# Causal masking of the second attention on GpSimd: four heads in one operation in place of two

## What was changed

GpSimd masks four heads with one operation, at every fourth step, in place of two heads at every second step. It waits for the exponentials of all four heads, and TensorE's wait counts one mask for each group of four.

```diff
@@ mix
                 if part == 3:
-                    pe.wait_ge(masked, 2 * k + 2)
+                    pe.wait_ge(masked, k + 1)
@@ gpsimd
             def mask(i):
 
-                pool.wait_ge(t_read, units_through(i + 1))
-                if i % 4 == 0 and i >= RING:
+                pool.wait_ge(t_read, units_through(i + 3))
+                if i >= RING:
                     pool.wait_ge(mix_done, i // 4 - 2)
                 at = i % RING
-                pool.tensor_tensor(pM[:, at:at + 2, :, :], pT[:, at:at + 2, 0:4:3, :],
-                                   causal[:].unsqueeze(1).broadcast_to([P, 2, 2, P]), ALU.mult).then_inc(masked, 1)
+                pool.tensor_tensor(pM[:, at:at + 4, :, :], pT[:, at:at + 4, 0:4:3, :],
+                                   causal[:].unsqueeze(1).broadcast_to([P, 4, 2, P]), ALU.mult).then_inc(masked, 1)
@@ the walk over the steps
-                if g % 2 and 0 <= g < NU:
-                    if g == 1:
+                if g % 4 == 3 and 0 <= g < NU:
+                    if g == 3:
                         pool.wait_ge(w_in, 5 * 16)
-                    mask(g - 1)
+                    mask(g - 3)
```

## The program it belongs to

```python
def _L1_attn_ref(content, Wq, Wk, Wv):
    # 16 heads of 8
    Q = (content @ Wq).reshape(b, n, HEADS, HEAD_DIM)
    K = (content @ Wk).reshape(b, n, HEADS, HEAD_DIM)
    V = (content @ Wv).reshape(b, n, HEADS, HEAD_DIM)
    scores = jnp.einsum('bqhd,bkhd->bhqk', Q, K) / math.sqrt(HEAD_DIM)
    alpha = jax.nn.softmax(scores, axis=-1)
    causal = jnp.tril(jnp.ones((n, n), dtype=bool))
    alpha = jnp.where(causal, alpha, jnp.zeros((), dtype=alpha.dtype))
    return jnp.einsum('bhqk,bkhd->bqhd', alpha, V).reshape(b, n, d)
```

## Baseline

| | before |
|---|---|
| median of 3 runs | 965.53 us (965.4 to 967.96) |
| profiled execution | 963.7 us, span 961.9 us |
| PE busy / DVE busy | 759.5 us (79%) / 573.0 us (60%) |
| ACT busy / POOL busy | 438.0 us (46%) / 347.8 us (36%) |
| mean granted TensorE clock | 0.879 |
| first and last start of a mask | 673.6 us, 910.4 us |

### Profiler output for the unedited kernel

One profiled execution on the slowest core, in us unless ns is written; L12 is line 12 of the kernel. 1 busy time (PEld: TensorE's weight loads), 2 busy tenths in 40 slices (PEclk: granted clock), 3 DMA queues, 4 the chain that ended last, 5 costly groups with the idle time before them and its releaser, 6 DMA issues. The chain is left out here.

```text
span 961.9 us, 23013 instructions
## 1 busy us (share of the span) xinstructions
PE 759.5 (79%) x8699; PEld 537.4 (56%) x8699; DVE 573.0 (60%) x1364; ACT 438.0 (46%) x1114; POOL 347.8 (36%) x430
## 2 busy tenths in 40 slices
PE   2789989798998989898229999926987888788835
PEld 1567767576776767686227777713544444444423
DVE  1599574656565575677623233325566878877676
ACT  2345655364554546364013232224775755654511
POOL 2151515142241515103640000044787775554610
PEclk9999999898997989799559999955899988997875
DMA  7414200010010001001155233014222202200000
GB/s 225 130 15 173 30 8 16 8 18 8 13 12 6 16 7 18 7 8 24 50 158 113 74 105 117 17 42 138 81 78 72 74 22 67 72 7 6 7 6 11
DMA packets 95714, 49.60 MB, mean 52 GB/s; under 512 B 59289, under 2 KB 89113, under 8 KB 94889
## 3 DMA queue, kind: packets, MB, share of 16 engines
q1 hardware_dynamic: 87120, 38.76, 15.7%
q10 hardware_dynamic: 6448, 5.26, 1.7%
q0 software_dynamic: 2048, 4.20, 1.5%
HBM read 34.53 MB, written 13.66 MB: 50 GB/s over the span
## 5 line engine op out<-in xcount | busy, mean ns | idle before, releaser
L737 ACT ACTIVATE probs<-bank,negmax 128x256 f32<-128x256 f32 x256 | 119.0, 473 | 85.9 <-DVE negmax L826 83.0
L563 PE MATMUL bank<-VT,pT 128*32 128x128 f32 (+1 forms) x4096 | 130.8, 271 | 3.8 <-DVE om L834 3.8
L1930 DVE TENSOR_REDUCE L_negmax<-bank 128x2 f32<-128x512 f32 x128 | 87.9, 691 | 64.8 <-PE bank L1525 61.9
L744 ACT ACTIVATE pT<-bank 128x512 f32<-128x512 f32 x128 | 76.5, 598 | 96.9 <-PE bank L537 96.3
L563 PEld LDWEIGHTS bank<-VT,pT 128*32 128x32 f32 x4096 | 102.3, 114 | 27.8 <-issue 26.0
L826 DVE TENSOR_REDUCE negmax<-bank 128x2 f32<-128x512 f32 x128 | 87.6, 684 | 35.0 <-PE bank L527 34.6
L1722 POOL TENSOR_TENSOR L_pT_masked<-L_pT,causal 128x512 f32<-128x512 f32 x64 | 84.1, 1316 | 44.6 <-ACT L_pT L1842 44.5
L521 PE MATMUL bank<-keys,Qc 64*128 64x256 f32 x512 | 79.1, 431 | 14.6 <-DVE Qr L406 8.6
L537 PE MATMUL bank<-ident,probs 128*128 128x128 f32 x512 | 83.8, 289 | 3.7 <-ACT pT L744 3.7
L527 PE MATMUL bank<-EK,Qr 128*128 128x160 f32 (+2 forms) x512 | 85.8, 314 | 0.0
L527 PEld LDWEIGHTS bank<-EK,Qr 128*128 128x128 f32 x512 | 72.0, 205 | 23.4 <-issue 23.4
(11 more groups left out here) (239 smaller groups left out, 1332.3 us busy)
## 6 DMA issues: line engine op xcount, KB each, us to landing
Q<-qk_parts_dram SPq DMA_DIRECT2D x15, 288.0 KB
K<-qk_parts_dram SPq DMA_DIRECT2D x45, 96.0 KB
G<-mod_rows_dram SPq DMA_DIRECT2D x2, 2048.0 KB, 10.4
W_sb<-in_W12T SPq DMA_DIRECT2D x8, 512.0 KB, 4.5
qk_parts_dram<-qk_parts SPq DMA_DIRECT2D x8, 384.0 KB, 2.8
expert_in<-zeros SPq DMA_DIRECT2D x8, 320.0 KB, 3.5
xe<-expert_in SPq DMA_DIRECT2D x8, 320.0 KB, 3.2
expert_out<-ye ACTq DMA_DIRECT2D x8, 320.0 KB, 5.4
```

Of the source, the lines that this page charges most:

```text
L563: mm = pe.matmul(out, pT[:, u % 2, jj, c, rows], vals, start=(n == 0), stop=(n == 1), skip_group_check=True)
L737: a = act.activation(probs[:, u % 4, jj, :], S_bank[u % 4][:, jj * S:(jj + 1) * S], ACT.Exp, bias=negmax[:, u % 4, jj:jj + 1], accum_out=s ...
L744: act.activation(pT[:, u % 2, :, :, :], PT_bank[:].rearrange("p (j c n) -> p j c n", j=2, c=2), ACT.Identity).then_inc(pT_ready, 1)
L1930: dve.tensor_reduce(negmax[:, i // MG % 2, :, i % MG], S_bank[i % NS][:].rearrange("p (c n) -> p c n", c=TB), AX.X, ALU.max, negate=True). ...
```

## Expected

TensorE was taken to set the pace in the second attention. Up to 4.7 us (hn) and 2.9 us (maxima parts), 7.6 us less 5.3 given back, made about 2.3 us gained: 963.2 us, range 958.5 to 968.5.

## Timing with the edit

Slower: a run takes 1.4% more time than it did.

| | before | after |
|---|---|---|
| median of 4 runs | 965.46 us (960.45 to 967.96) | 977.26 us (976.63 to 979.02) |
| ratio, with 95% interval | | 1.0142 [1.0107, 1.0178] |
| profiled execution, its span | 963.7, 961.9 us | 976.97, 975.2 us |
| PE / DVE busy | 759.5 / 573.0 us | 761.6 / 585.2 us |
| ACT / POOL busy | 438.0 / 347.8 us | 438.5 / 343.3 us |

The kernel is 1.4% slower, 11.8 us by the medians. GpSimd, whose work was changed, is busy 4.5 us less; VectorE, whose instructions are the same, is busy 12.2 us more.

What follows compares the result with a forecast made beforehand.

Steps and rivals of the forecast that it cites:

- What bounds the stage: Second attention, about 674 to 914 us: TensorE sets the pace, waiting 14.0 us for hn; GpSimd is not the limit.
- The masks would not be late for TensorE, nor at the end of the attention: Masks ready about 1.3 us later, read four steps later, nothing counted; last exponential plus 2.5 us is 912.8, before 913.33 us.
- Masking four heads would take 2.5 us: GpSimd in the second attention: 64 masks of 1.27 us become 32 of an estimated 2.5 us.
- The step that failed: At hn's last rounding operation, the mask begun at 771.12 us is gone; five waits at 0.94 us give at most 4.7 us.
- The second failed term: Mask at head 7's step lasts until about 768.0 us, not 766.8, over earlier hn rounding; 5.3 of 7.6 us given back.
- The way to the other side: VectorE stands still for whole long masks; eight hn and seven mid chains lose 0.3 to 0.5 us each: 971 us; slower 0.17.
- The gain from the parts of the maxima: TensorE's 2.9 us of waits for the parts of the maxima may shrink, as no mask stands right ahead of them.

## Looking back

### Why the prediction was wrong

The kernel became 1.42% slower (977.26 us against 965.46). The main cause of the measured outcome: **VectorE operations that meet a running mask stand until that instruction ends, and the change made each mask 2.36 us instead of 1.27 us.** With the masks at the change's own place and behind its own waits, but as two operations of two heads, the kernel took 965.9 us, 1.0004 [0.9975, 1.0032] times the kernel before, where the change takes 1.0142 times. Within this interval the whole loss is in the length of one instruction.

- **What bounds the stage.** I said that TensorE sets the pace, that it waits most for hn (the input of the feed-forward part, which VectorE rounds), and that GpSimd has time to spare. That holds: after the change TensorE waits 19.0 us for hn between 690 and 905 us (14.0 before) and 0.2 us for masks.
- **The masks would not be late for TensorE, nor at the end of the attention.** Both hold. The last mask ends at 924.68 us and its matmuls start at 925.25.
- **Masking four heads would take 2.5 us.** It takes 2.36; near enough.
- **The step that failed: that the mask over hn's last rounding operation, taken for that of heads 8 and 9, would be gone.** It is the mask of heads 10 and 11. GpSimd's own list tells: in step 9 it masks heads 8 and 9 and then scales `att`, in step 10 it splits the maxima and adds X, and the mask of heads 10 and 11 comes behind these, in step 11. The rows of the kernel before show just this order:

```profile
765.52 1.26 POOL L1722 TENSOR_TENSOR L_pT_masked<-L_pT,causal 128x512 f32<-128x512 f32 x1
767.47 0.84 POOL L1685 TENSOR_TENSOR L_att<-L_att,G 128x256 f32<-128x256 f32 x1 [0.69 <-DVE L_att L1940]
769.25 0.20 POOL L1731 CAST L_max_parts<-L_negmax 128x16 bf16<-128x16 f32 x1 [0.94 <-DVE L_negmax L1930]
...
770.26 0.22 POOL L1737 TENSOR_TENSOR L_max_parts<-L_max_rest,L_max_parts 128x16 bf16<-128x16 f32 x1
770.43 0.72 POOL L1689 TENSOR_TENSOR X<-X,L_att 128x256 f32<-128x256 f32 x1
771.12 1.44 POOL L1722 TENSOR_TENSOR L_pT_masked<-L_pT,causal 128x512 f32<-128x512 f32 x1
```

  So the change didn't take away the meeting but doubled it: hn's last operation, 1.37 us in five sequences, became 2.44 us in the same five, 5.4 us lost where I had booked up to 4.7 us won. GpSimd runs ahead of TensorE there (it needs only the exponential of head 11, which TensorE's scores of two steps earlier allow), so a mask of step 11 meets a VectorE operation of step 9, for which TensorE waits in step 10.
- **The second failed term: to give back 5.3 us because a longer mask, begun at 765.5 us and taken for the one at the step of head 7, would hold hn's earlier rounding operations.** That mask is the one of heads 8 and 9, the very one that the change takes away, and hn's eight earlier operations took 27.9 us in all after the change and 27.6 before. What got dearer besides hn's last operation stood nowhere in the sum: above all the first operation on mid (7.8 to 11.6 us) and the pair on y (4.6 to 7.0), which met the masks of other steps. GpSimd masked less in all, 78.2 us against 84.1, so the total of masking does not set the total that VectorE is held. With masks split into two only where hn is met, the kernel was 0.83% slower than before; with masks split everywhere else, 0.70% slower. Each half of the meetings is about half of the loss.
- **The way to the other side was named, with its mechanism, and underrated.** I gave it 971 us, by 0.3 to 0.5 us for each chain, and 0.17 for any slower outcome. hn's last operation lost 1.1 us at each meeting, the whole added length, because the meeting recurs at the same point in each of the five sequences. A wait lines it up: GpSimd starts to split the maxima behind a wait of 0.94 us for VectorE, its mask starts 1.86 to 1.87 us later in all five, before the change and after it, and hn's last operation 0.35 to 0.36 us behind the mask.
- **The gain from the parts of the maxima**, which I had counted up to 2.9 us, was small: between 690 and 905 us TensorE's wait for them went from 2.9 to 1.4 us.

The length alone is not fatal. With the masks still 2.36 us long but started two steps later, behind TensorE's wait for hn, the kernel took 960.76 us, 0.9965 [0.9935, 0.9995] times the kernel before: hn's last operation ran in 425 ns, and TensorE's wait for hn between 660 and 925 us fell from 19.0 to 10.8 us, against 3.4 us of new waits for masks. So what counts is both the length of a mask and what it meets.

The Trainium skill has this mechanism, in the page "SBUF — State Buffer", section "Who interferes with whom": VectorE and GpSimd share a pair of ports, taken for a whole instruction by the one that starts first, and a VectorE instruction with two SBUF inputs contends with a GpSimd instruction that reads SBUF. The traces agree: `hn<-hn_size,hn_amax`, with two SBUF inputs, took 425, 828, 1366 or 2445 ns with no mask, or masks of one, two or four heads, in its way, and the row maxima, a TENSOR_REDUCE, stayed at 691 ns.

What stays open: why four masks of one head (966.78 us, 1.0036 [1.0014, 1.0059]) gain nothing over two of two although VectorE is busy 3.1 us less; what makes up the 16.5 us between the same long masks at the two places; and why leaving the masks out altogether gives 38.6 us when VectorE's operations shrink by 30.9 and TensorE still waits 17.0 us for hn.

### What to carry to other kernels

Joining two GpSimd operations that read SBUF saved little here (0.19 us for a pair) and lengthened the held VectorE operation with two SBUF inputs from 1.37 to 2.44 us. Before such a change, list the VectorE operations whose duration is at times far above its minimum, find by name which GpSimd instruction covers them, and count on the full added length at each meeting that recurs in every turn. If the operation held is one for which TensorE waits, try to start the GpSimd instruction behind that wait: here this gave 0.9965 [0.9935, 0.9995] times the kernel before, against 1.0004 [0.9975, 1.0032] with the masks halved at their place (the intervals overlap).

### What the runs showed of the hardware

- hn's last operation, when held, ends 0.28 us after the mask, for a mask of 1.44 us as for one of 2.52. In the trace it starts 0.03 to 0.04 us behind the end of the operation before it (776.26 against 776.22 us after the change), so the hold shows as duration and not as idle time: VectorE was busy 12.2 us more with unchanged instructions. GpSimd's other operations hold it too: with the masks left out, one of the eight took 0.83 us, begun at 892.53 us inside an addition to X that GpSimd began at 892.29 and that lasted 0.78 us.
- Between two back-to-back GpSimd instructions the waiting VectorE operation gets in: behind the first of two masks hn's last operation ended after 1.37 us, while the second ran. Each of the two took 1.44 us, against a median of 1.28.
- Very small operations are held as well: a TENSOR_SCALAR on 128x2, 168 ns at its shortest, took 1926 ns at its longest after the change and 1053 before. The same section of the Trainium skill, in "SBUF — State Buffer", counts `tensor_scalar` among the instructions that can take the shared pair; these rows agree.
